# Expert tiles of a mixture-of-experts layer that write the finished output rows themselves, in place of a final stage

## The chip, the cores and the metric

One Trainium2 chip, one of its cores. The metric is the device time of one execution in microseconds (us), as the median of several runs.

## What is computed

Eight sequences of 256 tokens, 256 features each (T = 2048 tokens). A layer norm gives `xn`; a differential attention of 8 head pairs gives `s`; a mixture of 8 experts, of which each token uses two, gives the argument of a gate; the output is `x + s * silu(ffn)`. Cut to what matters:

```python
x = hidden_states                       # (8, 256, 256)
xn = layernorm(x)
s = attention(xn)                       # differential attention, out projection
# ffn: the two best of 8 experts for each token
logits = xn @ gate_w.T
top_vals, top_idx = top_k(logits, 2)
routes = softmax(top_vals) at top_idx, 0 elsewhere
for e in range(8):
    g, u = xn @ w_in_gate[e].T, xn @ w_in_up[e].T      # 704 wide
    out = out + routes[:, e] * ((silu(g) * u) @ w_out[e].T)
ffn = out + bias
return x + s * silu(ffn)
```

## The kernel before

The kernel writes one program for each engine by hand; the engines meet only at semaphores, and each engine's queue is in the order of its code. Products are taken three times, from high and low float16 halves (`three`, L659 to L663). There are four stages.

**Start (0 to about 64 us).** x and the weights are loaded, rows are normalised, split into halves and kept in `XROW`, two copies for each token (one for each of its experts), with fields behind the 512 half-precision values: field 256 is the row number in `y_dram` to which the expert's result goes (token for the first expert, T + token for the second), field 257 the routing weight. Routing puts the 4096 (token, expert) pairs in slots sorted by expert, filled up with pad rows to NS = 39 tiles of 128 rows.

**Attention (to about 567 us).** 64 steps over 8 sequences and 8 head pairs. In the first sequence POOL (GpSimd) also sends the rows of `XROW` to their slots in `xrow_dram`, with indirect transfers, a row index in each partition (`dispatch`, L539, and L553 for the pads). After each sequence `store_s` (L411) stores its rows of `s` in `s_dram`. Beside it the expert weights are loaded and split.

**Expert tiles (about 570 to 837 us).** `tiles` (L371 to L377) runs 39 tiles, the middle 32 in a loop of 4 for each turn (8 for TensorE). For tile i, on each engine in this order:
- SP: `load` (L453) brings 128 rows from `xrow_dram` into `xg`, one of four buffers, once the scatter from that buffer four tiles before has landed.
- PE: in the step of tile i, first third of the gate and up products, transposes of tile i-1's hidden values (L877), the other two thirds, transposes of tile i+1's rows (L739), then the down product of tile i-1 (the rows with `W`), which needs both halves of the hidden values.
- ACT: `hh` of tile i-1 (L1099, the high half of the hidden values), then the silu of tile i (L1104).
- DVE: `hl` of tile i-1 (L1464, the low half), `xev` of tile i+1 (L1322), the product of gate and up (L1471), and last L1485, which writes the weighted rows plus half of the bias of tile i-1 into `yy`, one of four buffers.
- POOL: one indirect transfer for each tile (L645), which scatters `yy` to `y_dram` by field 256.

**Final stage (837 to 869 us).** When all scatters have landed, SP loads both experts' rows of `y_dram` in 8 pieces into `FY` (L479; x and s are in `FX` and `FS` already, L474 and L466). For each piece DVE adds the two (L1494), ACT applies the silu (L1116), DVE multiplies by s (L1499), POOL adds x (L656; DVE for the last piece, L1512), and SP stores the piece (L482).

```python
                eng.wait_ge(s_yev, i)
                eng.sem_inc(s_scatter_turn, 1)
                q = (j + 3) % 4
                eng.indirect_dma_start(y_dram, ...field 256..., yy[:, q, :], None).then_inc(s_y_out[q], 16)
```

## Time and profile before

| | us |
|---|---|
| median of 3 runs (868.05, 868.18, 869.60) | 868.18 |
| the profiled execution: its span | 869.2 |
| the profiled execution: its own time | 869.60, the only one of the three that is longer than the span |
| PE busy | 738.8 (85%) |
| DVE busy | 606.4 (70%) |
| ACT busy | 468.6 (54%) |
| POOL busy | 365.1 (42%) |

The span runs from the first to the last instruction of the core; 0.4 us lie around it. PE is TensorE, DVE VectorE, ACT ScalarE, POOL GpSimd, SP SyncE, which here only issues transfers. L645 means line 645 of the kernel. Busy shares are averages over the four stages; what bounds a stage is seen in its own stretch. In rows of single instructions the number in square brackets is the engine's idle time before the instruction, and behind the arrow what ended it.

### The profile page before, as it was taken

To read this page: it belongs to the slowest core of one execution; us is meant where nothing else is said; L and a number is where in the kernel's file an instruction comes from. 1 tells how busy PE (TensorE), PEld (TensorE's weight loads), DVE (VectorE), ACT (ScalarE), POOL (GpSimd) and SP (SyncE) were. 2 spreads that over 40 slices of the span, in tenths; PEclk is the share of its full clock that TensorE was granted. 3 is DMA by queue.
4 is the path that set the end of the run, shared out by engine and by line. 5 is a ranking of instruction groups with operands and counts; after the bars stand their busy time and mean duration, and the time that the engine had idled before them with its cause. 6 is when DMAs were issued, how large, how long until landed. Compare 5 with 4: busy or idle time off the path is not lost. (4 is left out here: it accounts for less than half of the span.)

```text
span 869.2 us, 20044 instructions
## 1 busy us (share of the span) xinstructions
PE 738.8 (85%) x6338; PEld 590.8 (68%) x6339; DVE 606.4 (70%) x1381; ACT 468.6 (54%) x1376; POOL 365.1 (42%) x420
## 2 busy tenths in 40 slices
PE   1647898999999999999999999579999999999940
PEld 0535687888888888888888887446666667667620
DVE  6897777888888888888888888565344444444426
ACT  2825576777777777777777777453222222222211
POOL 3765776444444545444444577811111111111114
PEclk9977999999999999999999999879999999999975
DMA  9511141101110110111010111542111111111155
GB/s 312 209 34 50 68 126 56 35 13 45 45 33 12 45 33 15 42 39 39 12 45 33 37 56 35 207 173 82 38 45 41 36 42 42 36 42 42 32 210 195
DMA packets 25447, 59.46 MB, mean 68 GB/s; under 512 B 3585, under 2 KB 12929, under 8 KB 25153
## 3 DMA queue, kind: packets, MB, share of 16 engines
q1 hardware_dynamic: 20656, 47.63, 16.1%
q0 software_dynamic: 3744, 10.27, 3.3%
q10 hardware_dynamic: 1008, 1.07, 0.6%
q8 instruction: 22, 0.36, 0.2%
q14 instruction: 17, 0.13, 0.1%
HBM read 42.66 MB, written 16.29 MB: 68 GB/s over the span
## 5 line engine op out<-in xcount | busy, mean ns | idle before, releaser
L661 PE MATMUL PS<-W,WK 128*128 128x256 f16 (+1 forms) x618 | 170.8, 276 | 2.7 <-DVE WK L1464 2.1
L662 PE MATMUL PS<-W,WK 128*128 128x256 f16 (+1 forms) x618 | 170.6, 276 | 0.0
L663 PE MATMUL PS<-W,WK 128*128 128x256 f16 (+1 forms) x618 | 170.4, 276 | 0.0
L661 PE MATMUL PS<-WK 128*128 128x256 f16 (+1 forms) x448 | 116.2, 259 | 39.7 <-issue 23.5
L645 POOL DMA_INDIRECT y_dram<-WK x39 | 37.6, 963 | 232.7 <-DVE WK L1485 232.7
L603 POOL TENSOR_TENSOR rm<-ms,half_c 128x2 f32<-128x2 f32 x64 | 45.5, 711 | 195.9 <-DVE ms L1392 195.8
L663 PE MATMUL PS<-WK 128*128 128x256 f16 (+1 forms) x448 | 116.5, 260 | 0.0
L662 PE MATMUL PS<-WK 128*128 128x256 f16 (+1 forms) x448 | 116.5, 260 | 0.0
L661 PE MATMUL PS<-WK,W 128*128 128x256 f16 x384 | 107.8, 281 | 5.0 <-issue 2.7
L1011 ACT ACTIVATE WK<-PS,ngm 128x128 f32<-128x128 f32 (+1 forms) x256 | 105.4, 447 | 9.4 <-DVE ngm L1337 9.4
L662 PE MATMUL PS<-WK,W 128*128 128x256 f16 x384 | 107.7, 281 | 0.0
L663 PE MATMUL PS<-WK,W 128*128 128x256 f16 x384 | 107.5, 280 | 0.0
L1099 ACT ACTIVATE WK<-PS 128x768 f16<-128x768 f32 x39 | 31.6, 811 | 131.9 <-PE PS L877 131.9
L1464 DVE TENSOR_TENSOR WK<-PS,WK 128x768 f16<-128x768 f32 x39 | 37.4, 958 | 90.6 <-ACT WK L1099 90.6
L997 ACT ACTIVATE WK<-PS,qkb 128x256 f16<-128x256 f32 x192 | 82.3, 493 | 24.9 <-PE PS L663 24.8
L661 PE MATMUL PS<-GU,WK 128*128 x234 | 85.9, 367 | 7.9 <-DVE WK L1322 4.1
L1060 ACT ACTIVATE WK<-PS,rc 128x256 f32<-128x256 f32 x128 | 53.7, 471 | 69.0 <-DVE rc L1405 69.0
L1223 DVE SCALAR_TENSOR_TENSOR WK<-PS,qkb,WK 128x256 f16<-128x256 f32 x192 | 83.4, 476 | 4.4 <-ACT WK L997 3.4
L662 PE MATMUL PS<-GU,WK 128*128 x234 | 85.7, 366 | 0.0
L663 PE MATMUL PS<-GU,WK 128*128 x234 | 85.4, 365 | 0.0
L661 PEld LDWEIGHTS PS<-WK 128*128 128x128 f16 x448 | 44.0, 98 | 55.5 <-issue 52.1
L1347 DVE TENSOR_TENSOR WK<-PS,WK 128x512 f16<-128x512 f32 x64 | 44.3, 692 | 44.3 <-ACT WK L1023 44.1
(191 smaller groups left out, 1878.3 us busy)
## 6 DMA issues: line engine op xcount, KB each, us to landing
stage<-in_wgu SPq DMA_DIRECT2D x16, 704.0 KB, 4.1
WK<-xrow_dram SPq DMA_DIRECT2D x39, 129.0 KB, 2.1
GU<-in_wqkv SPq DMA_DIRECT2D x4, 1024.0 KB, 14.0
GU<-y_dram SPq DMA_DIRECT2D x8, 512.0 KB, 7.3
stage<-in_wd SPq DMA_DIRECT2D x4, 768.0 KB, 4.4
W<-in_wd SPq DMA_DIRECT2D x4, 768.0 KB, 6.7
GU<-in_x SPq DMA_DIRECT2D x4, 512.0 KB, 8.6
s_dram<-WK SPq DMA_DIRECT2D x8, 256.0 KB, 2.2
```

Source lines behind the costliest of these rows:

```text
L603: eng.tensor_tensor(rm[:, par, :], ms[:, par, :], half_c[:, 0:2], ALU.pow).then_inc(s_rms, 1)
L645: eng.indirect_dma_start(y_dram, bass.IndirectOffsetOnAxis(ap=xg[:, q, 256:257].bitcast(U32), axis=0), yy[:, q, :], None).then_inc(s_y_out ...
L661: nc.tensor.matmul(o, ah, bh, start=first, stop=False, **kw)
L662: nc.tensor.matmul(o, al_, bh, start=False, stop=False, **kw)
L663: return nc.tensor.matmul(o, ah, bl, start=False, stop=last, **kw)
L997: l = act(dst, bPJ[i][:, m * S:m * S + S], ACT.Identity, bias=qkb64[:, col:col + 1])
L1011: l = act(ee[:, par, m, c], bS[:, m, c], ACT.Exp, bias=ngm[:, par, q, m:m + 1], scale=SCALE, accum_out=rs[:, par, m, q:q + 1])
L1060: l = act(on[:, par, q, :], bPV[:, q * VD:q * VD + VD], ACT.Copy, scale=rc[:, par, q:q + 1])
L1099: act(hh[:, last, :], GUP[:, last, 0:768], ACT.Copy).then_inc(s_hhi, 1)
L1223: last = v.scalar_tensor_tensor(out=dst, in0=bPJ[i][:, m * S:m * S + S], scalar=qkb64[:, col:col + 1], in1=hi_, op0=ALU.add, op1=ALU.subtract)
L1347: v.tensor_tensor(otl[:, par, :], bOT, oth[:, par, :], ALU.subtract).then_inc(s_oTlo, 1)
L1464: v.tensor_tensor(hl[:, last, :], GUP[:, last, 0:768], hh[:, last, :], ALU.subtract).then_inc(s_hlo, 1)
```

## The change

The final stage is taken out, and each expert tile finishes its rows.

- `s_dram` becomes `xs_dram`, 512 values a row: x in the first half (one transfer from DRAM to DRAM on SP's queue, behind the first expert weight load), s in the second. Two more such transfers fill both halves of `y_dram` with x, so that every row there is finite from the beginning.
- Each row of `XROW` and of the pads gets two more fields: 258, the row of `y_dram` to which the token's other expert writes, and 259, the token.
- In its step i POOL now issues four indirect transfers: `gather_rows` (x and s of the tokens of tile i-1, into `xs`), `scatter_out` (finished rows of tile i-2 from `fg` to `out`), `gather_other` (the other expert's rows of tile i-1, into `yo`) and `scatter` (as before, tile i-1). Each stands behind waits.
- DVE's `combine_rows` at the head of step i works on tile i-2: it adds the other expert's rows to the tile's own, waits for ACT's silu (`gate`, at the head of ACT's step), multiplies by s and adds x.
- A token is thus written to `out` twice. What the tile that comes first writes is made of a row of the other expert that isn't there yet; the tile that comes second finds it and writes the finished row. So each scatter to `out` waits until the one before has landed, and `gather_other` of tile i waits until the scatter to `y_dram` of tile i-1 has landed. The last tile doesn't scatter to `y_dram`.
- SP's `load` of a tile waits for the scatter to `out` of the tile four before.

In the diff the lines of variables and semaphores that only follow from this are left out.

```diff
-ROW = 516
+ROW = 520
...
-    s_dram = nc.dram_tensor("s_dram", (T, D), F32, kind="Internal").ap()
+    xs_dram = nc.dram_tensor("xs_dram", (T, 2 * D), F32, kind="Internal").ap()
...
-        FX = gu32[:, 0:4096].rearrange("p (t d) -> p t d", t=NT)
-        FY = gu32[:, 4096:12288].rearrange("p (k t d) -> p k t d", k=2, t=NT)
...
-        FS = view(4096).rearrange("p (t d) -> p t d", t=NT)
+        xs = view(2 * 2 * D).rearrange("p (b n) -> p b n", b=2)
+        yo = view(2 * D).rearrange("p (b n) -> p b n", b=2)
+        fg = view(2 * D).rearrange("p (b n) -> p b n", b=2)
...
-                eng.dma_start(s_dram[ds(b * S, S), :].rearrange("(q p) d -> p q d", p=P),
+                eng.dma_start(xs_dram[ds(b * S, S), D:2 * D].rearrange("(q p) d -> p q d", p=P),
                               so.rearrange("p (q d) -> p q d", q=2)).then_inc(s_s_out, 16)
...
             load_gu(1, 0, 0)
+            eng.dma_start(xs_dram[:, 0:D], x).then_inc(s_x_copied, 16)
+            for k in range(2):
+                eng.dma_start(y_dram[k * T:k * T + T, :], x).then_inc(s_x_copied, 16)
             eng.wait_ge(s_xT_out, 16 * (B - 1))
...
-                if pos(t * 16):
-                    eng.wait_ge(s_y_out[j], t * 16)
+                if pos(t):
+                    eng.wait_ge(s_fin_out, t * 64 + (j - 3) * 16)
                 eng.dma_start(xg[:, j, :], xrow_dram[ds(t * (4 * P) + j * P, P), :]).then_inc(s_xg_in[j], 16)
...
-            eng.wait_ge(s_s_out, 16 * B + 16)
-            eng.dma_start(FS, s_dram.rearrange("(p t) d -> p t d", p=P)).then_inc(s_fin_s_in, 16)
             with eng.Fori(1, NS // 4) as t:
                 for j in range(4):
                     load(t, j)
             for j in range(NS % 4):
                 load(NS // 4, j)
...
-            eng.wait_ge(s_gup, NS)
-            eng.dma_start(FX, x.rearrange("(p t) d -> p t d", p=P)).then_inc(s_fin_x_in, 16)
-            for j in range(4):
-                eng.wait_ge(s_y_out[j], 16 * ((NS + 3 - j) // 4))
-            y2 = y_dram[0:2 * T, :].rearrange("(k p t) d -> p k t d", k=2, p=P)
-            for b in range(NT // 2):
-                eng.dma_start(FY[:, :, 2 * b:2 * b + 2, :], y2[:, :, 2 * b:2 * b + 2, :]).then_inc(s_fin_y_in[b], 16)
-            for b in range(NT // 2):
-                eng.wait_ge(s_fin_done, b + 1)
-                eng.dma_start(out.rearrange("(p t) d -> p t d", p=P)[:, 2 * b:2 * b + 2, :], FX[:, 2 * b:2 * b + 2, :]).then_inc(s_fin_out, 16)
-            eng.wait_ge(s_fin_out, 16 * (NT // 2))
+            eng.wait_ge(s_fin_out, 16 * NS)
...
             eng.iota(XROW[:, :, :, 256].bitcast(I32), pattern=[[P, NT], [T, 2]], base=0, channel_multiplier=1).then_inc(s_fields, 1)
+            eng.iota(XROW[:, :, :, 258].bitcast(I32), pattern=[[P, NT], [-T, 2]], base=T, channel_multiplier=1).then_inc(s_fields, 1)
+            eng.iota(XROW[:, :, :, 259].bitcast(I32), pattern=[[P, NT], [0, 2]], base=0, channel_multiplier=1).then_inc(s_fields, 1)
...
+                for f, first in ((256, 2 * T), (258, 0), (259, T)):
+                    eng.iota(PADR[:, :, f].bitcast(I32), pattern=[[P, NPAD]], base=first, channel_multiplier=1).then_inc(s_pad_rows, 1)
...
+            def index(q, f):
+                return bass.IndirectOffsetOnAxis(ap=xg[:, q, f:f + 1].bitcast(U32), axis=0)
+
+            def gather_rows(t, j):
+
+                i, q, last = t * 4 + j, (j + 3) % 4, (j + 1) % 2
+                if pos(i - 2):
+                    eng.wait_ge(s_fin_done, i - 2)
+                eng.wait_ge(s_xg_in[q], (t + (1 if j else 0)) * 16)
+                eng.sem_inc(s_scatter_turn, 1)
+                eng.indirect_dma_start(xs[:, last, :], None, xs_dram, index(q, 259),
+                                       bounds_check=T - 1, oob_is_err=False).then_inc(s_xs_in[last], 16)
+
+            def gather_other(t, j):
+
+                i, q, last = t * 4 + j, (j + 3) % 4, (j + 1) % 2
+                if not isinstance(i, int) or i >= 2:
+                    eng.wait_ge(s_y_out[(j + 2) % 4], (t + (1 if j >= 2 else 0)) * 16)
+                eng.sem_inc(s_scatter_turn, 1)
+                eng.indirect_dma_start(yo[:, last, :], None, y_dram[0:2 * T, :], index(q, 258)).then_inc(s_yo_in[last], 16)
+
             def scatter(t, j):
+
+                i, q = t * 4 + j, (j + 3) % 4
+                eng.wait_ge(s_yev, i)
+                eng.sem_inc(s_scatter_turn, 1)
+                eng.indirect_dma_start(y_dram, index(q, 256), yy[:, q, :], None).then_inc(s_y_out[q], 16)
...
+            def scatter_out(t, j):
+
+                i, q, par = t * 4 + j, (j + 2) % 4, j % 2
+                eng.wait_ge(s_fin_done, i - 1)
+                if pos(i - 2):
+                    eng.wait_ge(s_fin_out, (i - 2) * 16)
+                eng.sem_inc(s_scatter_turn, 1)
+                eng.indirect_dma_start(out, index(q, 259), fg[:, par, :], None,
+                                       bounds_check=T - 1, oob_is_err=False).then_inc(s_fin_out, 16)
+
+            def tile(t, j):
                 i = t * 4 + j
                 if isinstance(i, int) and i == 0:
-                    return
-                if pos(i):
-                    eng.wait_ge(s_yev, i)
-                eng.sem_inc(s_scatter_turn, 1)
-                q = (j + 3) % 4
-                eng.indirect_dma_start(y_dram, bass.IndirectOffsetOnAxis(ap=xg[:, q, 256:257].bitcast(U32), axis=0),
-                                       yy[:, q, :], None).then_inc(s_y_out[q], 16)
-
-            tiles(eng, scatter)
-            for j in range(4):
-                eng.wait_ge(s_y_out[j], 16 * ((NS + 3 - j) // 4))
-
-            eng.wait_ge(s_fin_x_in, 16)
-            for b in range(NT // 2 - 1):
-                t = slice(2 * b, 2 * b + 2)
-                eng.wait_ge(s_fin_mul, b + 1)
-                eng.tensor_tensor(FX[:, t, :], FX[:, t, :], FY[:, 1, t, :], ALU.add).then_inc(s_fin_done, 1)
+                    eng.wait_ge(s_x_copied, 48)
+                    eng.wait_ge(s_s_out, 16 * B + 16)
+                    return
+                gather_rows(t, j)
+                if not isinstance(i, int) or i >= 2:
+                    scatter_out(t, j)
+                gather_other(t, j)
+                if not isinstance(i, int) or i < NS:
+                    scatter(t, j)
+
+            tiles(eng, tile)
+            scatter_out(NS // 4 + 1, 0)
+            eng.wait_ge(s_fin_out, 16 * NS)
...
+            def gate(t, j):
+
+                i, par = t * 4 + j, j % 2
+                if isinstance(i, int) and i < 2:
+                    return
+                eng.wait_ge(s_fin_add, i - 1)
+                if pos(i - 3):
+                    eng.wait_ge(s_fin_out, (i - 3) * 16)
+                act(fg[:, par, :], yo[:, par, :], ACT.Silu).then_inc(s_fin_silu, 1)
...
+                gate(t, j)
...
-            for b in range(NT // 2):
-                eng.wait_ge(s_fin_add, b + 1)
-                act(FY[:, 1, 2 * b:2 * b + 2, :], FY[:, 0, 2 * b:2 * b + 2, :], ACT.Silu).then_inc(s_fin_silu, 1)
+            gate(NS // 4 + 1, 0)
...
+            def combine_rows(t, j):
+
+                i, par = t * 4 + j, j % 2
+                if isinstance(i, int) and i < 2:
+                    return
+                eng.wait_ge(s_yo_in[par], (t * 2 + j // 2) * 16)
+                eng.wait_ge(s_yev, i - 1)
+                v.tensor_tensor(yo[:, par, :], yo[:, par, :], yy[:, (j + 2) % 4, :], ALU.add).then_inc(s_fin_add, 1)
+                eng.wait_ge(s_fin_silu, i - 1)
+                eng.wait_ge(s_xs_in[par], (t * 2 + j // 2) * 16)
+                v.tensor_tensor(fg[:, par, :], fg[:, par, :], xs[:, par, D:2 * D], ALU.mult).then_inc(s_fin_mul, 1)
+                eng.wait_ge(s_fin_mul, i - 1)
+                v.tensor_tensor(fg[:, par, :], fg[:, par, :], xs[:, par, 0:D], ALU.add).then_inc(s_fin_done, 1)
...
+                combine_rows(t, j)
...
-            def before_gate(b):
-                t = slice(2 * b, 2 * b + 2)
-                eng.wait_ge(s_fin_y_in[b], 16)
-                v.tensor_tensor(FY[:, 0, t, :], FY[:, 0, t, :], FY[:, 1, t, :], ALU.add).then_inc(s_fin_add, 1)
-
-            def after_gate(b):
-                t = slice(2 * b, 2 * b + 2)
-                eng.wait_ge(s_fin_silu, b + 1)
-                v.tensor_tensor(FY[:, 1, t, :], FS[:, t, :], FY[:, 1, t, :], ALU.mult).then_inc(s_fin_mul, 1)
-
-            eng.wait_ge(s_fin_s_in, 16)
-            for b in range(NT // 2):
-                before_gate(b)
-                if b >= 1:
-                    after_gate(b - 1)
-            after_gate(NT // 2 - 1)
-
-            t = slice(NT - 2, NT)
-            eng.wait_ge(s_fin_x_in, 16)
-            eng.wait_ge(s_fin_mul, NT // 2)
-            eng.wait_ge(s_fin_done, NT // 2 - 1)
-            v.tensor_tensor(FX[:, t, :], FX[:, t, :], FY[:, 1, t, :], ALU.add).then_inc(s_fin_done, 1)
+            combine_rows(NS // 4 + 1, 0)
```

The order of the instructions in POOL's program, in the loop over the middle tiles. Before, with the end of the attention ahead of it (`W` and `stage` are weights, `WK` the buffer of `yy` and `xg`):

```order
L595 TENSOR_TENSOR W<-stage,W 128x1536 [waits s_wd_mul]
L645 DMA y_dram<-WK 4992x256 [waits s_yev] x3
L374 UNCONDITIONAL_BRANCH
L374 ISA
L645 DMA y_dram<-WK 4992x256 [waits s_yev]
L642 REGISTER_ALU
```

With the change, from the scatter of one tile to that of the next (L641 is `gather_rows`, L666 `scatter_out`, L650 `gather_other`, L657 `scatter`, in lines of the changed kernel):

```order
L657 DMA y_dram<-WK 4992x256 [waits s_yev]
L641 DMA WK<-xs_dram,WK 128x512 [waits s_fin_done,s_xg_in1]
L664 REGISTER_ALU [waits s_fin_done]
L666 DMA out<-WK 2048x256 [waits s_fin_out]
L650 DMA WK<-y_dram,WK 128x256 [waits s_y_out0]
L655 REGISTER_ALU
```

Three transfers have moved in between two scatters; the middle one waits for DVE's last instruction on the tile before (`s_fin_done`), and `gather_other` stands behind it.

The order in DVE's program, one tile of the loop. Before:

```order
L1464 TENSOR_TENSOR WK<-PS,WK 128x768 [waits s_yp,s_hhi]
L1319 REGISTER_ALU
L1322 COPY WK<-PS 128x512 [waits s_gup,s_xgTp]
L1471 SCALAR_TENSOR_TENSOR WK<-PS,WK 128x704 [waits s_hTp,s_silu]
L1485 SCALAR_TENSOR_TENSOR WK<-PS,WK,fb_s 128x256 [waits s_yp]
```

With the change (L1536 is L1485 of before, L1515 is L1464, L1358 is L1322, L1522 is L1471):

```order
L1499 TENSOR_TENSOR WK<-WK 128x256 [waits s_yev,s_yo_in1]
L1502 TENSOR_TENSOR WK<-WK 128x256 [waits s_xs_in1,s_fin_silu]
L1504 TENSOR_TENSOR WK<-WK 128x256 [waits s_fin_mul]
L1515 TENSOR_TENSOR WK<-PS,WK 128x768 [waits s_yp,s_hhi]
L1355 REGISTER_ALU
L1358 COPY WK<-PS 128x512 [waits s_gup,s_xgTp]
L1522 SCALAR_TENSOR_TENSOR WK<-PS,WK 128x704 [waits s_hTp,s_silu]
L1536 SCALAR_TENSOR_TENSOR WK<-PS,WK,fb_s 128x256 [waits s_yp]
```

Three instructions with four waits have moved ahead of L1515, between L1536 of one step and the low half of the hidden values that PE waits for.

## Rows read from the trace of the kernel before

**Rows 1.** Busy time by stretch, 700 to 800 us (us, busy and count by engine, clock, DMA share, GB/s).
```profile
700.00:800.00 100.00, 98.26 (x702) 67.33 (x701) 41.38 (x60) 23.84 (x31) 15.37 (x16) 1.00 0.13 39
```
**Rows 2.** Timeline of one expert tile, all engines, and an L1485 early in the stage.
```profile
600.96 0.48 DVE L1485 SCALAR_TENSOR_TENSOR WK<-PS,WK,fb_s 128x256 f32<-128x256 f32 x1 [0.51 <-PE PS L663]
...
804.15 0.48 DVE L1485 SCALAR_TENSOR_TENSOR WK<-PS,WK,fb_s 128x256 f32<-128x256 f32 x1 [0.51 <-PE PS L663]
805.43 0.96 POOL L645 DMA_INDIRECT y_dram<-WK  x1 [5.45 <-DVE WK L1485]
806.10 0.81 ACT L1099 ACTIVATE WK<-PS 128x768 f16<-128x768 f32 x1 [3.38 <-PE PS L877]
806.94 0.96 DVE L1464 TENSOR_TENSOR WK<-PS,WK 128x768 f16<-128x768 f32 x1 [2.31 <-ACT WK L1099]
808.39 0.27 PE L661 MATMUL PS<-W,WK 128*128 x1
810.56 0.48 DVE L1485 SCALAR_TENSOR_TENSOR WK<-PS,WK,fb_s 128x256 f32<-128x256 f32 x1 [0.51 <-PE PS L663]
```
**Rows 3.** DMA issues (count, KB each, median us to landing).
```profile
y_dram<-WK POOLq DMA_INDIRECT x39, 2.4
out<-GU SPq DMA_DIRECT2D x8, 256.0 KB, 2.0
WK<-xT_dram SPq DMA_DIRECT2D x7, 256.0 KB, 2.6
GU<-in_x SPq DMA_DIRECT2D x1, 2048.0 KB, 7.6
```
**Rows 4.** Timeline from the last tiles to the end.
```profile
830.25 0.48 DVE L1485 SCALAR_TENSOR_TENSOR WK<-PS,WK,fb_s 128x256 f32<-128x256 f32 x1 [0.42 <-PE PS L663]
830.91 0.81 ACT L1099 ACTIVATE WK<-PS 128x768 f16<-128x768 f32 x1 [2.00 <-PE PS L877]
833.00 0.39 PE L661 MATMUL PS<-W,WK 128*128 x1 [2.13 <-DVE WK L1464]
836.84 0.48 DVE L1485 SCALAR_TENSOR_TENSOR WK<-PS,WK,fb_s 128x256 f32<-128x256 f32 x1 [4.13 <-PE PS L663]
862.64 0.69 DVE L1512 TENSOR_TENSOR GU<-GU 128x512 f32<-128x512 f32 x1 [1.25 <-POOL GU L656]
```
**Rows 5.** POOL's timeline in the first sequence, where indirect transfers follow one another.
```profile
73.08 0.96 POOL L539 DMA_INDIRECT xrow_dram<-GU,sli  x1 [0.30 <-issue]
...
88.43 1.00 POOL L553 DMA_INDIRECT xrow_dram<-GU,sp  x1 [0.80 <-POOL GU L547]
```
**Rows 6.** L1376, DVE with two SBUF inputs (ns), and ACT's L1060, from the page.
```profile
L1376 DVE SCALAR_TENSOR_TENSOR WK<-WK,al x27: 350/476/480, 199.6 to 296.9; 128x256 f32<-128x256 f32 x14, 128x128 f32<-128x128 f32 x13
...
L1060 ACT ACTIVATE WK<-PS,rc 128x256 f32<-128x256 f32 x128 | 53.7, 471 | 69.0 <-DVE rc L1405 69.0
```
**Rows 7.** Timeline where the loop of tiles begins.
```profile
591.13 0.95 DVE L1464 TENSOR_TENSOR WK<-PS,WK 128x768 f16<-128x768 f32 x1
...
592.04 1.06 POOL L645 DMA_INDIRECT y_dram<-WK  x1 [23.21 <-DVE WK L1485]
...
592.37 0.28 PE L661 MATMUL PS<-W,WK 128*128 x1 [0.55 <-issue]
```
**Rows 8.** SP's queue around the place of the new copies.
```profile
60.64 0.34 SPq L406 DMA_DIRECT2D stage<-in_wgu  x1
113.61 0.34 SPq L399 DMA_DIRECT2D WK<-xT_dram  x1
```
**Rows 9.** DVE beside POOL, in the first sequence and in the final stage.
```profile
94.27 0.96 POOL L539 DMA_INDIRECT xrow_dram<-GU,sli  x1 [0.31 <-issue]
...
94.99 0.75 DVE L1376 SCALAR_TENSOR_TENSOR WK<-WK,al 128x128 f32<-128x128 f32 x2
...
849.50 1.65 POOL L656 TENSOR_TENSOR GU<-GU 128x512 f32<-128x512 f32 x1 [1.23 <-DVE GU L1499]
849.94 1.75 DVE L1499 TENSOR_TENSOR GU<-WK,GU 128x512 f32<-128x512 f32 x1
```

More of the change, by code:

```diff
@@ L331, in build @@
         s_scatter_turn = sem("s_scatter_turn")
-        s_fin_x_in = sem("s_fin_x_in")
-        s_fin_s_in = sem("s_fin_s_in")
-        s_fin_y_in = [sem(f"s_fin_y_in{i}") for i in range(NT // 2)]
+        s_x_copied = sem("s_x_copied")
+        s_xs_in = [sem(f"s_xs_in{i}") for i in range(2)]
+        s_yo_in = [sem(f"s_yo_in{i}") for i in range(2)]
         s_fin_add = sem("s_fin_add")
@@ L546, in pad_rows @@
                 eng.wait_ge(s_pad_zero, 1)
-                eng.iota(PADR[:, :, 256].bitcast(I32), pattern=[[P, NPAD]], base=2 * T, channel_multiplier=1).then_inc(s_pad_rows, 1)
+                for f, first in ((256, 2 * T), (258, 0), (259, T)):
+                    eng.iota(PADR[:, :, f].bitcast(I32), pattern=[[P, NPAD]], base=first, channel_multiplier=1).then_inc(s_pad_rows, 1)
             def dispatch_pads(k):
                 eng.wait_ge(s_pad_slots, 1)
-                eng.wait_ge(s_pad_rows, 1)
+                eng.wait_ge(s_pad_rows, 3)
                 eng.indirect_dma_start(xrow_dram, bass.IndirectOffsetOnAxis(ap=sp[:, k:k + 1].bitcast(U32), axis=0),
@@ L632, in _ @@
             eng.wait_ge(s_slots_ready, 1)
-            eng.wait_ge(s_fields, 3)
+            eng.wait_ge(s_fields, 5)
             steps(eng, step)
-            def scatter(t, j):
+            def index(q, f):
[8 more added lines that the diff above has]
+                                       bounds_check=T - 1, oob_is_err=False).then_inc(s_xs_in[last], 16)
```

## The prediction

> **What bounds the kernel now.** I read the busy time by stretch first. While the tiles run, PE is busy 98.26 of 100 us at the full clock of 2.4 GHz, and POOL 15.37 [rows 1]: the stage is PE's, and POOL has room. Then the timeline of one tile [rows 2]. Call T the end of L1485, which finishes a tile's rows (804.15 + 0.48 = 804.63). The next comes at 811.04, so the period is 6.41 us. With PE's pauses where its loop turns it is more: from 601.44 to 830.73 there are 35 tiles, 6.55 us each [rows 2, 4]. Counted from T: POOL's scatter starts at 0.80, ACT's `hh` at 1.47, DVE's `hl` at 2.31 and ends at 3.27, and PE's down product, which needs `hl`, starts at 3.76. DVE is idle from T to 2.31, and `hl` could be 0.49 us late before PE noticed.
>
> Last, the end [rows 4]. The last tile's rows are ready at 837.32, DVE's last instruction ends at 863.33, and the span at 869.2. The 26 us between the first two are the final stage: scatters landing, loads, and DVE and POOL in turn over 8 pieces. PE does nothing there, so this time can be taken out whole.
>
> **What the end costs afterwards.** DVE still has to add, wait for the silu, multiply and add for 256 columns. A DVE instruction on two SBUF inputs of 256 columns takes 0.48 and an ACT one 0.47 [rows 6], and a handover 0.03 (`hh` ends at 806.91, `hl` starts at 806.94 [rows 2]). So 3 x 0.48 + 0.47 + 3 x 0.03 = 2.00 us. Then POOL starts 0.80 after what it waited for and the scatter lands 2.4 us after its start [rows 2, 3]. Before, from the end of L1512 there were about 0.05 to SP's issue and 2.0 to the landing [rows 3], so 869.2 - 863.33 - 2.05 = 3.82 us remain behind the last landing; I keep them.
>
> The last but one tile's combination now lies between L1485 and the last `hh` and `hl`, where PE has no other work to cover it. The other expert's rows come 0.8 us after T (next part), so the silu ends at T + 0.8 + 0.48 + 0.03 + 0.47 = T + 1.78 and the last add at 2.80; then `hl`, 0.03 + 0.96, and PE at 3.82 instead of 833.00 - 830.73 = 2.27: 1.55 us later. New end without any other effect: 837.32 + 1.55 + 2.00 + 0.80 + 2.4 + 3.82 = 847.9, that is **21.3 us less**.
>
> **What the tiles cost afterwards.** Each tile now issues four indirect transfers. Where they follow one another they start every 1.27 us (0.96 and 0.30 idle), also behind a wait that is already fulfilled; where the wait is not fulfilled the start comes 0.80 late [rows 5]. Four take 5.1 us, below 6.41: POOL's time alone is covered by PE's. But they are in a row. From T: `scatter` 0.80, `gather_rows` 2.07, `scatter_out` 3.34, `gather_other` 4.61. How long a gather takes is not in this trace. Below it is bounded by the scatter, 2.4; above by the difference between a 256 KB load (2.6) and a 256 KB store (2.0) added to that, 3.0 [rows 3]. I take 2.6, nearer to the row of the same queue. The rows land at T + 7.2, which is 0.8 us after the next T, and DVE's three instructions wait for them: `hl` ends at 0.8 + 2.00 + 0.96 = 3.76, just when PE wants it. So the slack is used up.
>
> There is also a closed **cycle**: DVE combines a tile (2.00), POOL starts `scatter_out`, for which it has waited (0.80), `gather_other` of the next tile stands behind it (1.27), lands (2.6), and only then DVE combines that tile. That is 6.67 us, against 6.55 that PE needs: 0.12 more in each tile, over 34 tiles **4.1 us more**. With the bounds of the gather the cycle is 6.47 (nothing more) to 7.07 (0.52 x 34 = 17.7).
>
> At the loop's start DVE is behind, since it has just split the last weights: `hl` starts at 591.13 and PE follows at 592.37 [rows 7]. Now the combination of the first tile comes before it: 591.21 + 2.00 + 0.96 + 0.03 = 594.2, so PE is 1.8 later. One tile on, the first scatter at 592.04 puts `gather_other` at 592.04 + 3 x 1.27 = 595.85, landing at 598.45, 1.6 after that T, 0.8 beyond the slack (that T is PE's start plus 2.65, as from 808.39 to 811.04 [rows 2]: 592.37 + 2.65 + 1.8 = 596.8). Another 0.1 follows: **2.7 us more**. Its ends are 1.8 and 4.
>
> The smaller edits. POOL's two short index fills in the first sequence, next to a memset, I take as **0.3 us**; the other two lie at the start where POOL waits for weights. The three copies of x are 6.3 MB read and as much written. SP issues them after 60.64, and the next transfer on its queue is at 113.61, 53 us later [rows 8]. A load of 2 MB takes 7.6 us [rows 3]; if a copy takes twice that, the three take 46, which fits: nothing, with an upper end of 5 us if they take 58. The loads of x and s that go away were beside other work: nothing. SP's `load` waits later: `scatter_out` of the tile four before has landed at T + 3.34 + 2.4 = 5.8, and 2.6 on the rows are there, 2.0 after the following T, while the transposes that read them come just before the down product at 3.76: covered, until the cycle grows by over 1 us.
>
> **Sum.** 21.3 - 4.1 - 2.7 - 0.3 = 14.2 us less: a span of 855.0, with 0.4 around it 855.4 against the profiled execution's own 869.60. That is 1.4 above the median of 868.18, so I predict **854.0 us**.
>
> The Trainium skill (DMA: Bandwidth & Descriptors, Anatomy of one DMA) fits a transfer from GpSimd as 2.0 us and the bytes at 436 GB/s; for 128 KB that is an estimate of 2.3 us, near the scatter's row, and the cycle by it would be 6.37 and cost nothing.
>
> **Rivals.**
> 1. The cycle is hidden: the gather lands like the scatter and DVE's instructions are shorter than 0.48. Then the 4.1 us fall away, and some of the start: 849. For it speaks that the cycle is only 0.12 over; against it, that register instructions with waits of their own stand in it, which I count as nothing.
> 2. Every transfer behind a wait starts as after an unfulfilled one, 0.96 + 0.80 = 1.76 apart. POOL then needs 7.04 for four, the cycle is 7.16, and 0.61 x 34 = 20.7 replaces 4.1: 871. Against it stand seven L553 with fulfilled waits, 1.27 behind the transfer ahead, as L539 in the row of 73.08 [rows 5].
> 3. The gather takes over 3.0 us, since it reads scattered rows behind 256 KB of `gather_rows` and beside SP's loads. At 3.4 the cycle is 7.47 and costs 31 instead of 4.1: 881.
> 4. **Slower by contention at SBUF.** In the final stage DVE's L1499 takes 1.75 while POOL's L656 runs [rows 9], where L1512, of the same form, takes 0.69 [rows 4]. If POOL's transfers hold DVE up in this way, the last add, due at T + 2.32, waits until `gather_rows` has written its descriptors at 3.03, 0.7 later, in the middle of the cycle: 7.37, 0.82 x 34 = 28 instead of 4.1: 878. It decides from 0.4 us on. Against it: two L1376, with two SBUF inputs, take 0.75 beside an L539 [rows 9], as their 0.35 and 0.48 alone with a small overlap [rows 6]. By the Trainium skill (SBUF — State Buffer, Who interferes with whom) a DVE instruction with two SBUF inputs contends with a GpSimd instruction that reads SBUF, as an indirect transfer does its indices. The rows bear it out for L656 and not for L539.
> 5. The copies of x are slow and hold up the second sequence's load: 5 to 10 us, 859 to 864.
>
> **How the numbers follow.** The forecast, with a cycle between 6.6 and 6.95, 0.50; rival 1 0.23; rival 5 0.06; rival 2 0.08; rival 3 0.08; rival 4 0.05. The range runs from 847.5 (rival 1 with a cheaper start) to 872 (rival 2); outside are rivals 3 and 4 and the ends of the others, about 2 in 10. The measurement tells 0.2%, 1.7 us, from no change. Faster than 866.4: the forecast, rivals 1 and 5, 0.79. Within 1.7 us: parts of rivals 2 and 3, 0.04. Slower: the rest, 0.17.
>
> **What would show it.** Between two `scatter` of the steady state I expect about 6.67 us on average, with DVE's first add waiting for the transfer from `y_dram` in most tiles and PE idle for a tenth of a us before the down product. Right ends: `gather_other` to landing near 2.6, transfers 1.27 apart, the three DVE instructions and the silu 2.0 us. Wrong if PE stays at 98% busy (rival 1), if POOL's spacings are 1.76 (rival 2), if the landing is 3 us or more (rival 3), if DVE's multiply or add is over 0.8 us (rival 4), or if the attention ends later than in this trace (rival 5). The last tile's rows should be followed by about 9 us to the end of the span.

## The result, and the profile after

The kernel after takes 876.06 us (median of 6 runs, 873.11 to 877.59), the kernel before 870.28 (6 runs, 868.05 to 871.23). The ratio is 1.0077, 95% interval 1.006 to 1.0095: slower by 0.8%, where 1.6% faster was forecast (854.0 against 868.18). The profiled execution has a span of 873.8 and a time of its own of 875.52.

The busy time by stretch, 700 to 800 us, in the columns of [rows 1]:

```profile
700.00:800.00 100.00, 92.10 (x641) 61.42 (x640) 54.50 (x98) 26.35 (x42) 56.59 (x56) 0.99 0.33 101
```

PE has fallen from 98.26 to 92.10: six us in a hundred are now waits. The clock is as good as full, so nothing is lost by slower matmuls here. POOL has gone from 15.37 to 56.59, and still is idle for 43: no engine is full. That is how a chain looks, and not a lack of throughput.

The ledger, with T as in the prediction (now the end of L1536):

| stretch | before | forecast | after |
|---|---|---|---|
| T of the third tile | 601.44 | 604.4 | 603.99 |
| from there to the last T | 235.88 (to 837.32) | 241.5 | 259.76 (to 863.75) |
| last T to the end of the span | 31.88 | 9.0 | 10.05 |
| span | 869.2 | 855.0 | 873.8 |

The first and the third row came out nearly as forecast (the first in part by luck, see below). The middle lost 23.9 us where 5.65 were allowed. DVE's timeline over one tile, and POOL's over the same stretch (start, duration, engine, line; in brackets the idle time before and what ended it):

```profile
734.13 0.48 DVE L1536 SCALAR_TENSOR_TENSOR WK<-PS,WK,fb_s 128x256 f32<-128x256 f32 x1 [0.73 <-PE PS L691]
735.94 0.42 DVE L1499 TENSOR_TENSOR WK<-WK 128x256 f32<-128x256 f32 x1 [1.33 <-DMA WK<-y_dram,WK]
736.93 0.43 DVE L1502 TENSOR_TENSOR WK<-WK 128x256 f32<-128x256 f32 x1 [0.56 <-ACT WK L1127]
737.39 0.43 DVE L1504 TENSOR_TENSOR WK<-WK 128x256 f32<-128x256 f32 x1
737.73 0.95 DVE L1515 TENSOR_TENSOR WK<-PS,WK 128x768 f16<-128x768 f32 x1
...
741.15 0.49 DVE L1536 SCALAR_TENSOR_TENSOR WK<-PS,WK,fb_s 128x256 f32<-128x256 f32 x1 [1.12 <-PE PS L691]
742.86 0.43 DVE L1499 TENSOR_TENSOR WK<-WK 128x256 f32<-128x256 f32 x1 [1.22 <-DMA WK<-y_dram,WK]
```

```profile
735.43 1.00 POOL L657 DMA_INDIRECT y_dram<-WK  x1 [1.36 <-DVE WK L1536]
736.74 1.03 POOL L641 DMA_INDIRECT WK<-xs_dram,WK  x1 [0.30 <-issue]
738.81 1.03 POOL L666 DMA_INDIRECT out<-WK  x1 [1.04 <-DMA y_dram<-WK]
740.15 0.96 POOL L650 DMA_INDIRECT WK<-y_dram,WK  x1 [0.31 <-issue]
```

Read it as a ring. DVE's L1499 starts when the other expert's rows have landed (735.94). The combination ends at 737.39 + 0.43 = 737.82, 1.88 later. POOL's L666, `scatter_out`, starts at 738.81, 0.99 after that. (The page names the scatter to `y_dram` as its releaser; that one started at 735.43 and lands after 2.4 us, and L666 waits for `s_fin_done` and for the scatter to `out` before it. A releaser is inferred, so look at what the wait names.) `gather_other` starts 1.34 after `scatter_out`, and the next L1499 2.71 after that, at 742.86. The ring takes 6.92 here. The hidden values' low half L1515 starts right behind the combination, 3.12 after T, where 2.31 was its place before and 0.49 of lateness was free [rows 2]: so PE is late in each tile.

The page's medians for the transfers, and DVE's largest wait between 600 and 840 us (total, times, longest):

```profile
WK<-xs_dram,WK POOLq DMA_INDIRECT x39, 3.4
WK<-y_dram,WK POOLq DMA_INDIRECT x39, 2.8
out<-WK POOLq DMA_INDIRECT x39, 2.5
y_dram<-WK POOLq DMA_INDIRECT x38, 2.4
```

```profile
DVE WK L1499 <- DMA WK<-y_dram,WK: 45.0, 33, 3.0
```

The medians over all tiles: combination 1.87, `scatter_out` 1.00 behind it, `gather_other` 1.33 later, landing 2.80, sum 7.00. The median period is 7.02. From the third T to the last but one there are 35 periods, 251.44 us, against 229.29 before: 22.15 more. Of these 35 x (7.00 - 6.55) = 15.7 are the ring. Three periods of 8.71, 8.42 and 9.37 are 5.5 more than three of 7.00, and 0.9 is the rest. The last period adds 1.73 (forecast 1.55).

Two of the long periods are landings. This is the longest, 4.51 us from `gather_other` at 631.26 to:

```profile
635.77 0.42 DVE L1499 TENSOR_TENSOR WK<-WK 128x256 f32<-128x256 f32 x1 [3.01 <-DMA WK<-y_dram,WK]
```

The third has a late start on POOL: `gather_other` follows `scatter_out` by 2.86 instead of 1.33, though the scatter that it waits for had started 5.7 us before.

```profile
785.12 1.08 POOL L657 DMA_INDIRECT y_dram<-WK  x1 [2.02 <-DVE WK L1536]
786.51 1.17 POOL L641 DMA_INDIRECT WK<-xs_dram,WK  x1 [0.30 <-issue]
787.99 1.03 POOL L666 DMA_INDIRECT out<-WK  x1 [0.30 <-DMA y_dram<-WK]
790.85 0.97 POOL L650 DMA_INDIRECT WK<-y_dram,WK  x1 [1.84 <-DVE WK L1536]
```

**The start of the loop.** The sum came out nearly right by a route that was partly another. PE's first matmul of the second down product, and the busy time by stretch around it (the last but two figure is the granted clock as a share of full):

```profile
593.47 0.39 PE L689 MATMUL PS<-W,WK 128*128 x1 [2.45 <-issue]
```

```profile
592.00:593.40 1.40, 0.00 (x0) 0.00 (x0) 1.40 (x3) 0.73 (x2) 1.09 (x2) 0.89 0.27 94
593.40:594.00 0.60, 0.53 (x3) 0.41 (x4) 0.60 (x2) 0.00 (x0) 0.29 (x2) 0.50 0.00 0
594.00:595.00 1.00, 1.00 (x7) 0.69 (x6) 0.30 (x1) 0.00 (x0) 0.91 (x1) 0.50 0.69 147
...
596.00:597.00 1.00, 1.00 (x8) 0.83 (x7) 0.00 (x0) 0.00 (x0) 0.18 (x1) 0.75 0.13 29
597.00:598.00 1.00, 1.00 (x7) 0.41 (x6) 0.49 (x2) 0.00 (x0) 0.00 (x0) 1.00 0.51 139
```

The first T is at 590.41, PE starts 3.06 later; before it was 592.37 - 591.21 = 1.16 (591.21 is the first T of that trace, and 595.03 the second): 1.90 more, forecast 1.8. But the 2.45 us in which PE stood still were followed by a granted clock of 0.50, which is 1.2 GHz, until about 596.5. A matmul there takes 0.39 instead of 0.28 [rows 7], and from PE's start to the second T pass 4.12 instead of 2.66, 1.46 more. In return the late `gather_other` cost nothing (the next period is 6.40), since T was late too. The same pause did not always have this effect. In e8_index_only (below) PE stood still just as long, the matmul behind it took 0.28, and the granted clock stayed at 1.00:

```profile
593.30 0.28 PE L694 MATMUL PS<-W,WK 128*128 x1 [2.45 <-issue]
```

The Trainium skill (TensorE: Matmul & The Clock Gate, The HAM clock gate) names these two clocks, 1.2 and 2.4 GHz, the lower after idling. The trace agrees with its 0.50; the 1.00 in e8 shows that a pause of 2.45 us need not bring the lower one.

### The profile page after: what moved, and what is told of

It is laid out like the page before. It is cut to its first block, busy times and chain, and to the rows that moved or that the text cites. A ratio compares the mean times of both kernels' runs of the same rounds, so it can differ in the third digit from the quotient of the medians.

```text
span 873.8 us, 20657 instructions
## 1 busy us (share of the span) xinstructions
PE 743.4 (85%) x6338; PEld 589.2 (67%) x6339; DVE 634.7 (73%) x1481; ACT 475.7 (54%) x1407; POOL 475.2 (54%) x533
## 4 chain that ended last, share of the span: by engine, by line
PE 66%; DVE 10%; issue 9%; POOL 5%; ACT 5%; DMA 4%; POOLq 0%; ACTq 0%; SPq 0%; DVEq 0%
PE PS L689 20%; PE PS L690 18%; PE PS L691 18%; PE PS L829 3%; PE PS L905 2%; PE PS L799 2%; DMA WK<-y_dram,WK 2%; POOL xrow_dram L532 2%; ACT WK L1039 2%; DVE W L1352 1%; DVE rc L1441 1%; DMA GU<-in_x 1%; PE PS L767 1%; POOL rm L597 1%; ACT WK L978 1%
## 5 line engine op out<-in xcount | busy, mean ns | idle before, releaser
L689 PE MATMUL PS<-WK,W 128*128 128x256 f16 x384 | 106.7, 278 | 4.0 <-issue 2.7
L1127 ACT ACTIVATE WK<-WK 128x256 f32<-128x256 f32 x39 | 16.2, 417 | 169.9 <-DVE WK L1499 169.9
L690 PE MATMUL PS<-WK,W 128*128 128x256 f16 x384 | 106.6, 278 | 0.0
L691 PE MATMUL PS<-WK,W 128*128 128x256 f16 x384 | 106.5, 277 | 0.0
L689 PEld LDWEIGHTS PS<-W,WK 128*128 128x128 f16 x618 | 61.4, 99 | 34.9 <-issue 26.6
L657 POOL DMA_INDIRECT y_dram<-WK x38 | 38.3, 1007 | 68.9 <-DVE WK L1536 66.3
## 6 DMA issues: line engine op xcount, KB each, us to landing
xs_dram<-in_x SPq DMA_DIRECT2D x1, 2048.0 KB, 12.6
```

Of the source, the lines that this page charges most:

```text
L657: eng.indirect_dma_start(y_dram, index(q, 256), yy[:, q, :], None).then_inc(s_y_out[q], 16)
L689: nc.tensor.matmul(o, ah, bh, start=first, stop=False, **kw)
L690: nc.tensor.matmul(o, al_, bh, start=False, stop=False, **kw)
L691: return nc.tensor.matmul(o, ah, bl, start=False, stop=last, **kw)
```

## The experiments

Each is an edit of the kernel after unless it says otherwise. The ratios are to the kernel before on the same chip, with 95% intervals; spans and periods are of the profiled execution. "Head" and "late" say where gate and combination stand: ahead of the two halves of the hidden values, or behind them.

| run | order on POOL | load | combination | us | ratio | span | median period |
|---|---|---|---|---|---|---|---|
| after | scatter_out first | one | head | 876.06 | 1.0077 | 873.8 | 7.02 |
| e1_other_first | gather_other first | one | head | 868.01 | 0.9992 [0.9973, 1.001] | 864.1 | 6.85 |
| e5_index_apart | gather_other first | two | head | 856.90 | 0.9866 [0.984, 0.9893] | 853.2 | 6.41 |
| e7_all_late | gather_other first | two | late | 850.59 | 0.9785 [0.9757, 0.9812] | 848.8 | 6.41 |
| e8_index_only | scatter_out first | two | head | 876.75 | 1.0087 [1.006, 1.0113] | 875.2 | 7.02 |
| e10_late_in_cycle | scatter_out first | one | late | 877.90 | 1.011 [1.0073, 1.0147] | 876.2 | 7.19 |

**e1_other_first: the ring is opened.** `gather_other` no longer stands behind the wait for the combination.

```diff
                 gather_rows(t, j)
+                gather_other(t, j)
                 if not isinstance(i, int) or i >= 2:
                     scatter_out(t, j)
-                gather_other(t, j)
```

> Edit: in each step POOL issues gather_other before scatter_out; all else as in the changed kernel. Theory (a closed cycle of combination 1.87, late start of scatter_out 1.00, scatter_out to gather_other 1.33, landing 2.80 = 7.00 us sets the tile period): scatter_out is no longer in the cycle, gather_other starts about 4.0 us after T, lands at 6.8, and the period falls to PE's 6.55 us; span about 851, some 23 us below the changed kernel's 873.8, and faster than before. Rival (four transfers a tile and their traffic slow PE and DVE): period stays near 7.0 to 7.2, span 868 or more.

Measured: 868.01, ratio 0.9992 [0.9973, 1.001]. The span is 9.7 shorter than that of the kernel after, not 20 and more. The period is 6.85, which is neither the 6.55 expected nor the 7.0 or more of the rival. The ring was a bound, but a second one stood close behind it. The waits between 600 and 840 us, of DVE, PE and, in a second view, SP's queue:

```profile
DVE WK L1499 <- DMA WK<-y_dram,WK: 15.9, 23, 2.0
...
PE PS L767 <- DMA WK<-xrow_dram: 7.0, 12, 1.4
```

```profile
SPq L456 <- DMA out<-WK: 209.5, 33, 8.8
```

DVE's wait for the rows has shrunk from 45.0 to 15.9. But PE's transposes (L767) now wait for the load of their rows, 12 times; in the kernel after that was once, 0.2. SP's `load` waits for a landing in `out`, and `scatter_out` now comes one place later in POOL's row. So the load itself became the next suspect.

**e5_index_apart: e1 and a buffer freed by its early readers.** `load` waits for the scatter to `out` only because the row indices are fields of the same buffer. They get a small transfer and a buffer of their own; the rows' load waits for L1536 of the tile four before (and, as SP's queue is in order, stands behind the index load of the tile ahead, which still waits for a scatter to `out`).

```diff
-                    eng.wait_ge(s_fin_out, t * 64 + (j - 3) * 16)
+                    eng.wait_ge(s_yev, t * 4 + (j - 3))
                 eng.dma_start(xg[:, j, :], xrow_dram[...]).then_inc(s_xg_in[j], 16)
+                if pos(t):
+                    eng.wait_ge(s_fin_out, t * 64 + (j - 3) * 16)
+                eng.dma_start(ix[:, j, :], xrow_dram[..., 256:260]).then_inc(s_ix_in[j], 16)
```

> Edit on top of the run with gather_other first: the four index fields of a tile are loaded by a small transfer of their own into a small buffer, and the load of the tile's rows waits only until DVE has read the weights of the tile four before (s_yev), no longer for the scatter to out. Theory (with the cycle gone, what keeps the period at 6.94 instead of 6.55 us is mostly the load of the rows, which waits for the scatter to out and reaches PE's transposes late): PE's waits for the load vanish, period about 6.6, the tiles from the third to the last in about 239 instead of 249.7 us, span about 853. Rival (long landings and POOL's and PE's pauses keep it up): period stays over 6.85, span over 862.

Measured: 856.9, ratio 0.9866 [0.984, 0.9893], span 853.2 as expected. The median period is 6.41, PE's own, and PE is busy 97.00 of 100:

```profile
700.00:800.00 100.00, 97.00 (x692) 65.98 (x690) 59.43 (x106) 28.93 (x45) 62.54 (x61) 1.00 0.37 109
```

**e8_index_only: the load alone.** The same edit in the kernel after, without e1's order.

> Edit: the changed kernel in its own order (scatter_out ahead of gather_other), with the index fields loaded apart so that the load of rows no longer waits for the scatter to out. Theory (two bounds, one behind the other: the cycle of 7.00 us, and only without it the load): the cycle still sets the period, median 7.0, span 870 to 874. Rival (the load alone was the cause, and the order only helped it): period near 6.6, span near 855.

Measured: 876.75, ratio 1.0087 [1.006, 1.0113], and a median period of 7.02, as without the edit: nothing gained. The load is no bound while the ring is there: DVE still waits for the rows in 32 tiles, and the ring's four terms still add up to 7.03. The edit is worth 11 us in e1's kernel (868.01 to 856.90, by the ratios 1.3%) and nothing in this one.

**e3_rows_between: one transfer more in the ring.** `gather_rows` stands between `scatter_out` and `gather_other`.

```diff
-                gather_rows(t, j)
                 if not isinstance(i, int) or i >= 2:
                     scatter_out(t, j)
+                gather_rows(t, j)
                 gather_other(t, j)
```

> Edit: gather_rows stands between scatter_out and gather_other, so that it is inside the cycle; the same transfers otherwise. Theory of the cycle: one more spacing of 1.33 in each tile, period 8.3 us, 34 x 1.33 = 45 us more, a span near 919. Rival (the number of transfers or their bytes set the period): the same as the changed kernel, 874 within 3 us.

Measured: 938.32, ratio 1.0789 [1.0756, 1.0822], mean period 8.90, where 8.3 and a span of 919 were expected (it is 936.0). POOL's timeline:

```profile
743.94 1.00 POOL L666 DMA_INDIRECT out<-WK  x1 [3.87 <-DVE WK L1504]
745.25 1.05 POOL L641 DMA_INDIRECT WK<-xs_dram,WK  x1 [0.30 <-issue]
746.60 0.98 POOL L650 DMA_INDIRECT WK<-y_dram,WK  x1 [0.30 <-issue]
```

The place in the ring costs 2.66 instead of 1.33, as expected. What was not expected is the landing: 3.30 instead of 2.80, when `gather_other` starts 1.35 behind the 256 KB of `gather_rows`. That it stands behind them is not enough: in e1 and e5 it does too, but 1.9 us or more behind, and lands after 2.8 as ever. The ring's sum is then 1.87 + 0.99 + 2.66 + 3.30 = 8.82. That the sum of the four terms gives the period at two lengths, 7.00 and 8.82, is the strongest evidence for the ring.

**e2_waits_swapped: the lag of `scatter_out`.** It starts 1.00 behind the combination, where I had taken 0.80. It has two waits; here their order is exchanged, so that the one that is fulfilled last is written last.

```diff
-                eng.wait_ge(s_fin_done, i - 1)
                 if pos(i - 2):
                     eng.wait_ge(s_fin_out, (i - 2) * 16)
+                eng.wait_ge(s_fin_done, i - 1)
```

> Edit: scatter_out waits first for the scatter to out before it, which has long landed, and then for DVE's last instruction. Theory (part of the 1.00 us from DVE's last instruction to the start of scatter_out is the second wait that stands behind the first): the start comes 0.80 us after, as for the scatter that has one wait; the cycle falls from 7.00 to 6.80, 0.2 x 34 = 7 us less, a span near 867. Rival (the 1.00 is a fixed cost of a transfer to out, or of its bounds check): nothing changes, 873.8 within 1.5 us.

Measured: the lag is 0.91, the median period 6.93, the ratio 1.0017 [1.0002, 1.0031]. Swapping the waits takes 0.09 off the lag and about as much off the period. So the order of the two waits explains about half of the 0.20; `scatter`, behind one wait alone, starts 0.82 after T in the same trace. The other half stays open; `scatter_out` also has another target and a bounds check, which no run separates. Outside the loop, in the last five tiles of the kernel after, its lag is 0.95 and not 1.00. The time fell by more than 0.09 x 36 = 3.2 us by its ratio, but the long landings of single tiles move the time of a run by as much, so I read the period and not the time.

**e9_half_gather: the bytes of `gather_rows`.** Half the bytes, x alone; the multiply takes x in place of s.

```diff
-                eng.indirect_dma_start(xs[:, last, :], None, xs_dram, index(q, 259),
+                eng.indirect_dma_start(xs[:, last, 0:D], None, x, index(q, 259),
```

> Edit: the changed kernel, with gather_rows fetching 1 KB of x for each token from the input instead of 2 KB of x and s; the multiplication takes x for s, so the output is another. It measures what gather_rows' bytes add to the landing of gather_other. Theory (gather_rows has landed by then, its bytes are not in the cycle): gather_other lands after 2.8 us as before, period 7.0, span within 3 us of 873.8. Rival (the transfers share the queue and the bytes lengthen the landing): landing 2.5 or less, period 6.7, span near 863.

Measured: one run, 875.68, span 874.0. `gather_other` still lands after 2.80, and the median period is 7.01. With `scatter_out` between the two gathers, 2.6 us or more apart, the bytes of the first are not in the landing of the second. Whether they are at 1.35 apart was not tested: e3 shows a longer landing there, but its bytes were not varied.

**e4_no_final: how much the final stage is worth.** The kernel before without it; it ends with one store of one tile's rows.

```diff
-            for b in range(NT // 2):
-                eng.dma_start(FY[:, :, 2 * b:2 * b + 2, :], y2[...]).then_inc(s_fin_y_in[b], 16)
...
+            eng.dma_start(out[0:P, :], yy[:, 0, :]).then_inc(s_fin_out, 16)
+            eng.wait_ge(s_fin_out, 16)
```

> Edit to the kernel before: the final stage is left out, and nothing put in its place (the output is not computed: one tile's rows are stored). Both theories: the last tile's rows at 837.3 as before, then 0.8 + 2.4 + about 2 for a store + 3.8, a span near 846: the most that taking out the final stage can give is some 23 us. If the tiles were held up by anything of the final stage (its loads of x and s), they would be earlier than 837.

Measured: 847.39, ratio 0.975 [0.9723, 0.9776], span 844.2. So about 2.5% is what hiding the final stage could reach. The premise of the change holds: the gain was there to be had, and the tiles gave it back.

The last T is at 834.03, where 837.3 was expected. Tiles held up by the final stage are not the reason, since from the third T to the last but one both traces take 229.3. The first T is 1.65 earlier, ahead of anything that was edited, and the last period is 4.92 instead of 6.59. In both traces PE waits 2.13 us before the last down product. In the kernel before it goes on at a granted clock of 0.50 ([rows 4] has its matmul of 0.39), here at 1.00. The stretch in the kernel before, and PE's first matmul and the stretch here:

```profile
834.00:835.00 1.00, 1.00 (x7) 0.71 (x5) 0.00 (x0) 0.00 (x0) 0.00 (x0) 0.50 0.76 324
```

```profile
831.37 0.28 PE L648 MATMUL PS<-W,WK 128*128 x1 [2.13 <-DVE WK L1447]
829.00:834.00 5.00, 2.38 (x21) 1.68 (x18) 1.52 (x3) 0.81 (x1) 0.96 (x1) 1.00 0.07 26
```

So 1.67 of the 25.0 us by which the span is shorter are the clock of one last product, and 21.7 are the end itself (31.88 against 10.19).

**e6_ends_late: e5 with the combination behind the halves in two steps.** In e5 gate and combination stand ahead of `hh` and `hl`, where PE waits. In the first and the last step they are put behind them.

```diff
-                combine_rows(t, j)
+                late = isinstance(i, int) and i in (2, NS)
+                if not late:
+                    combine_rows(t, j)
...
                     v.tensor_tensor(hl[:, last, :], GUP[:, last, 0:768], hh[:, last, :], ALU.subtract).then_inc(s_hlo, 1)
+                if late:
+                    combine_rows(t, j)
```

> Edit on top of the run with the index apart: in the first and the last step in which rows are combined, the gate and the combination stand behind the high and low halves of the hidden values instead of ahead. Theory (at the start 1.8 us and at the end 1.1 to 1.5 us of the combination are on PE's path): about 3 us less than that run, span about 850. Rival (DVE's time there is covered): no difference over 0.5 us.

Measured: 855.47, ratio 0.9851 [0.9823, 0.9879], span 852.6, only 0.6 less. The last T is 2.5 earlier (840.73 against 843.22), part of it by the clock (in the last product it is 1.00 here and 0.50 from about 841 on in e5), but the last but one combination, put behind, delays the last one, which ends at 844.53 against 845.12. At the start the first period falls from 5.71 to 4.07 and the next rises from 6.78 to 8.67: the lateness moved one tile on. Moving it in two steps alone gains nothing; it has to move in all.

**e7_all_late: e5 with the combination behind the halves in every step.**

```diff
-                combine_rows(t, j)
...
                     v.tensor_tensor(hl[:, last, :], GUP[:, last, 0:768], hh[:, last, :], ALU.subtract).then_inc(s_hlo, 1)
+                combine_rows(t, j)
```

> Edit on top of the run with the index apart: in every step the gate and the combination stand behind the two halves of the hidden values. DVE's combination then needs the gathered rows 3.3 us after T instead of at T, so landings of up to 4.5 us are covered. Theory (what is left over PE's own 6.55 comes from late gathers ahead of the low half): period 6.55, span 848 to 850. Rival (the combination now holds up the copy of the next tile's transposed rows and the product, which PE needs next): period 6.7 to 7.2, span over 856.

Measured: 850.59, ratio 0.9785 [0.9757, 0.9812]: 2.1% faster than the kernel before and 2.9% faster than the kernel after. PE is busy 98.27 of 100, as before the change (98.26), with the same four transfers on POOL in each tile; so their number and their traffic are not what slowed the kernel after. The 35 periods from the third T to the last but one take 230.4 against 229.3 before. The last T is at 837.26, in the kernel before at 837.32, but the last product ran at a clock of 1.00 here and 0.50 there, and the last period is 5.16 against 6.59. Then 11.5 us follow. DVE's timeline over one tile:

```profile
736.36 0.96 DVE L1519 TENSOR_TENSOR WK<-PS,WK 128x768 f16<-128x768 f32 x1 [2.31 <-ACT WK L1142]
737.23 0.42 DVE L1504 TENSOR_TENSOR WK<-WK 128x256 f32<-128x256 f32 x1
738.21 0.42 DVE L1507 TENSOR_TENSOR WK<-WK 128x256 f32<-128x256 f32 x1 [0.56 <-ACT WK L1132]
738.67 0.42 DVE L1509 TENSOR_TENSOR WK<-WK 128x256 f32<-128x256 f32 x1
```

L1519 is `hl`, and starts at once behind ACT's `hh`; the add (L1504) follows without a wait, because its rows have landed by then (one wait for them in the whole stage, 33 in the kernel after).

**e10_late_in_cycle: the same move in the kernel after.** Gate and combination behind the halves, POOL's order and the load as they are.

> Edit: the changed kernel in its own order and with its own load, only the gate and the combination stand behind the two halves of the hidden values, as in the run with all of them late. Theory (a closed cycle, so that slack at one place of it gives nothing): combination, start, spacing and landing are still one after the other, 7.0 us a tile; median period 7.0, span 868 to 874, at most the 3 us of the two ends better. Rival (the rows were only late against T, and 2.3 us more room absorb it): median period 6.41, span near 850.

Measured: 877.9, ratio 1.011 [1.0073, 1.0147], no better than the kernel after. The ring's four terms still add up to 7.04, but the median period is 7.19, and the waits between 600 and 840 us are others than in the kernel after:

```profile
PE PS L767 <- DMA WK<-xrow_dram: 13.7, 23, 1.4
...
DVE WK L1499 <- DMA WK<-y_dram,WK: 4.5, 8, 1.5
```

DVE waits for the rows in 8 tiles instead of 33, since in most the combination now stands behind an `hl` that ends later than the rows land. And PE waits for the load in 23: `scatter_out` starts 6.05 after T (739.21 against 733.16) instead of 4.20, and the load waits for its landing. So the rival's 6.41 is excluded, but this run meets two bounds at once, the ring and the load, and does not tell how much each holds. The move with the load apart and `scatter_out` first was not run. The same edit is worth 6.3 us in e5's kernel, where the ring is open and the load apart.

## Why the prediction was wrong

Point by point, by its own steps.

- **The end: right.** "Last tile's rows to the end about 9 us" is 10.05. The last combination takes 1.89 (2.00), `scatter_out` starts 0.95 behind it (0.80), and from its start to the span's end are 7.2 (6.2). With the last period 20.1 are gained, forecast 21.3.
- **The start: nearly right as a sum, and that by luck** (+2.55, forecast 2.7 and 0.3), by another route from PE's start on. Of the 3.36 more from the first T to the second 1.90 are the wait, and 1.46 the clock of 1.2 GHz, which the prediction had not in view; the 0.9 for the late gather did not come. In e8, where the clock stayed at 1.00, the two periods are 5.72 and 7.51, that is 1.90 and 1.10 more than before: there the steps came nearly as forecast (1.8 and 0.9). The first T was 0.8 earlier, which hides the rest. That is chance: the kernel before has it at 591.21 and e4, with the same code up to there, at 589.56.
- **The cycle: the step that failed.** Its mechanism was named rightly; its size was not. "DVE combines a tile (2.00), POOL starts `scatter_out` (0.80), `gather_other` (1.27), lands (2.6)" gave 6.67. They measure 1.87, 1.00, 1.33 and 2.80: 7.00. Only 0.12 of the forecast lay above PE's 6.55, so 0.33 more made the term 15.7 instead of 4.1. The upper end of 7.07 held; I took 2.6, below the middle of the bounds of that one term, and no bounds at all for the other three. The estimate by the Trainium skill (DMA: Bandwidth & Descriptors, Anatomy of one DMA) of 2.3 us for the gather's landing is further off; the 2.80 decides.
- **The rest of the middle.** Another 6.4 us are single tiles in which a landing takes over 4 us or POOL starts late. The ring has no slack for these, and each goes into the time. Ahead of `hl` it is small even with the ring open: in e5 a landing of 4.35 gives a period of 8.49. In e7, where the rows are needed 3.0 after T, one tile of the stage waits for them.
- **The load: right for this kernel, and too short a look.** "Covered until the cycle grows by over 1 us" held (e8). But it was the next bound, as near behind as e1 shows.
- **The copies and short index fills: right.** The copies landed after 12.6 us and, in the median of the other two, 19.1, and the attention was not later.
- **Rivals.** 1 is not met: PE is at 92.10. 2 is not: the spacing is 1.33 to 1.34, not 1.76 (of the seven L553 that speak against it six had a fulfilled wait, the one of [rows 5] had not). 3 is not, by the median of 2.80, though three landings are over 3.3. 4 is not: L1502 and L1504 take 0.43 beside POOL's transfers, never 0.8. 5 is not. Rival 4's number, 878, is nearest to 876.06, and that is luck, as its mechanism is not there; the likeliest case was given 0.50 with a range from 6.6 to 6.95, and the truth lay 0.05 beyond it. The chance of slower, 0.17, was too low for a sum in which each 0.1 us of the cycle is 3.5 us of the time, so that 0.4 use up the whole gain.
- **The time around the span.** I took 0.4 us, from 869.60 and 869.2. In the six runs of the kernel after, and in each experiment, it is 1.7 to 1.8. That is 1.3 us of the miss.

What stays open: what decides whether a pause of PE of 2.1 to 2.5 us is followed by the lower clock; and why single gathers take over 4 us and POOL starts some transfers 1.0 or 1.5 late. The two longest landings come at about the same places in four runs: they end at 635.8 and 651.2 us here, 634.4 and 650.0 in e2, 635.6 and 651.0 in e8, 636.9 and 652.1 in e9. So chance is unlikely. No experiment was aimed at them.

## What to carry to other kernels

When work of the last stage is moved into a loop, write down the ring: each wait that leads from one tile's result back to the next tile's input, with each queue that it passes. If the sum is within a tenth or two of the loop's period, it is not known which of them sets the time, and each tenth is paid in every tile; then open the ring. Here that was the order of two transfers (fetch what the next tile needs ahead of the store that waits for this one), a buffer freed by its last early reader, and the new work behind what the bounding engine waits for. The three together are worth 2.9%. Each of the last two, tried alone, gained nothing while the ring was closed; the two together were not tried there.

## What the runs showed of the hardware

- `scatter`, which waits for one semaphore, starts 0.82 us after it; `scatter_out`, with two waits, 1.00, or 0.91 with the last-fulfilled wait written last (e2).
- Indirect transfers of 128 KB land 2.4 to 2.5 us after their start when they scatter and 2.80 when they gather. Started 1.35 behind a gather of 256 KB, which itself takes 3.4, the gather takes 3.30 (e3); 1.9 or more behind it 2.8 (e1, e5). The scatters now occupy POOL for 1.00 to 1.02 instead of 0.96 [rows 2].
- After PE stood still for 2.45 us its granted clock was 0.50 for about 3 us, and that cost 1.46 us; after the same pause in e5 and e8 it stayed at 1.00. After a pause of 2.13 it was 0.50 in the kernel before and 1.00 in e4, and that made 1.67 us. In e3, where PE waits about as long in many tiles (2.26 at 744.11), the mean granted clock from 700 to 800 us is 0.91:

```profile
700.00:800.00 100.00, 83.16 (x528) 54.14 (x529) 42.65 (x79) 19.93 (x33) 46.54 (x47) 0.91 0.27 82
```
